# Attention heads laid out by DMAs instead of TensorE transposes, in a three-block transformer kernel

### What does this kernel compute?

```python
h = tok_block(x)                                     # A: embedding, single-head attention, MLP, two whole-sequence norms
h = h + causal_attention(layernorm(h), W_qkv, W_proj)   # B: 12 heads, softmax under a causal mask
h = h + ffn_block(layernorm(h), ...)                 # C:
#   logits = x @ w_router.T; probs = softmax(logits); each of 4 experts takes its 128 best tokens of 256
#   y = layernorm(x); per expert: h = (y * in_mask) @ w1.T + b1      (768 hidden + 576 query/key/value channels)
#   x_attn = attention(q, k, v) (12 heads); x_mlp = gelu(hidden)
#   o = concat(x_mlp, x_attn) @ w2.T + b2, gated and masked per expert; out = x + o[:192] + o[192:]
```

### Which lines change?

The columns of the query and key weights are regrouped on the host, and the projections are taken with channels on partitions (`front_heads`), for the next item, at the end of a step. ScalarE writes the high halves of all queries and keys as one tile `HI`, VectorE the low halves as `LO`. Twelve DMAs per item, issued by SyncE, spread them over the rows of `QT`; they replace the 24 transposes and their copies. The maxima go to a small tile `MX`; two transposes, one copy and two DMAs put them into row 63 of each head, in place of 12 transposes and a copy. Between the chunks of the second scores the step now holds the second layer (`back_fc2`), block B's projection, and the router with its transposes. The second layer of an ffn item stood behind the first scores, and the first half of the next item stood between the chunks. GpSimd stages the next ffn item behind the gating of the last one, and the inputs of an item are prepared one step earlier, with three buffers `xT`.

Cut to its core, in the order SyncE, GpSimd, ScalarE, VectorE, TensorE, host:

```diff
         XS = two("XS", [P, HALVES, 4 * P], F16)
-        xT = two("xT", [P, 4, TOKENS], F16)
-        QS = two("QS", [P, HALVES, 2 * HEADS, SLOT], F16)
+        xT = [sb(f"xT{k}", [P, 4, TOKENS], F16) for k in range(3)]
+        HI = sb("HI", [P, HEADS // 4, TOKENS], F16)
+        LO = sb("LO", [P, HEADS // 4, TOKENS], F16)
+        MX = sb("MX", [P, HALVES, 2, PAIRS], F16)
+        MT = sb("MT", [HEADS, TOKENS], F16)
...
+            def transpose_x(g):
...
+                    sp.dma_start_transpose(xT[g % 3][:, :, h * P:(h + 1) * P], XS[g % 2][:, h, :]).then_inc(x_landed[g % 2].sem, 16)
+            def place_heads(g):
+                if g >= 2:
+                    S, n = at(g - 2)
+                    sp.wait_ge(S["s2"].sem, S["s2"].done(n))
+                def place(src, first, term, j):
+                    rows = slice(2 * HD * (2 * (first > 0) + j), 2 * HD * (2 * (first > 0) + j + 1))
+                    blocks = slice(first + PAIRS // 2 * j, first + PAIRS // 2 * (j + 1))
+                    sp.dma_start(QT[g % 2][term:P:TERMS, blocks, :], src[rows]).then_inc(heads_landed[j], 16)
+                sp.wait_ge(G["hi"].sem, G["hi"].done(g))
+                for j in range(2):
+                    for first, term in ((0, 0), (0, 1), (PAIRS, 0), (PAIRS, 2)):
+                        place(HI, first, term, j)
+                    if j == 0:
+                        sp.wait_ge(G["lo"].sem, G["lo"].done(g))
+                    for first, term in ((0, 2), (PAIRS, 1)):
+                        place(LO, first, term, j)
+            def place_maxima(g):
+                sp.wait_ge(G["mTs"].sem, G["mTs"].done(g))
+                for b in range(2):
+                    row = SLOT * (b + 1) - 1
+                    sp.dma_start(QT[g % 2][row:row + 1, 0:PAIRS, :], MT[PAIRS * b:PAIRS * (b + 1), :]).then_inc(maxima_landed, 16)
...
+            place_heads(0)
+            for j in range(ITEMS + 2):
+                for g in groups_at(2, j):
+                    rows_to_dram(g)
+                if j + 2 < SEQS:
+                    transpose_x(j + 2)
+                if 0 <= j - 5 < SEQS:
+                    rows_to_all(j - 5)
+                if SEQS <= j + 2 < ITEMS:
+                    transpose_x(j + 2)
+                if j < ITEMS:
+                    place_maxima(j)
+                if j + 1 < ITEMS:
+                    place_heads(j + 1)
+                if j >= SEQS + 2:
+                    store(j - SEQS - 2, j % 2)
...
                 if rows:
                     affine_rows(*rows)
-                if soon:
-                    stage_masked(pool, nc.gpsimd, *soon)
-                if last:
-                    n, s = last
+                if back:
+                    n, s = back
                     pool.wait_ge(S["zb"].sem, S["zb"].done(n))
...
+            def front_high(g):
+                act.wait_ge(G["qk"].sem, G["qk"].done(g))
+                if g:
+                    for k in range(2):
+                        act.wait_ge(heads_landed[k], 16 * PAIRS * g)
+                nc.scalar.activation(HI[:].rearrange("p a b -> p (a b)"), bank(1, 2)[:, 0:HEADS // 4 * TOKENS], ACT.Copy, scale=1 / WS).then_inc(G["hi"].sem, 1)
...
-            def front_qk(S, n, s):
...
-            def front_last_heads(S, n, s):
...
+            def causal_step(j, mid, back, last):
+                for g in groups_at(2, j):
                     choice_exp(g)
                 if mid:
                     exps(B_, CAUSAL2, *mid, (0, 1))
...
+                if last:
+                    rows_T(*last)
...
                 if mid:
                     raw_heads(B_, *mid)
+                front_high(j + 1)
+                front_v(j + 1)
...
+                exps(S, FULL, *mid, (0, 1))
+                if rows:
+                    rows_T(*rows)
...
+                exps(S, FULL, *mid, (2, 3, 4, 5))
...
+                if soon:
+                    front_high(soon)
+                    front_v(soon)
+                heads_T(S, *mid)
...
+            def front_low(g):
+                dve.wait_ge(G["hi"].sem, G["hi"].done(g))
+                nc.vector.scalar_tensor_tensor(LO[:].rearrange("p a b -> p (a b)"), bank(1, 2)[:, 0:HEADS // 4 * TOKENS], 1 / WS,
+                                               HI[:].rearrange("p a b -> p (a b)"), ALU.mult, ALU.subtract).then_inc(G["lo"].sem, 1)
...
-            def split_queries(S, n, s):
...
-            def split_keys(S, n, s):
...
-            def first_heads(S, n, s):
...
+                    if k == 0:
+                        dve.wait_ge(G["mT"].sem, G["mT"].done(number(S, n) - 1))
+                    dst = MX[:, h, :, h0 // 2:(h0 + nh) // 2]
...
-            def requeries(S, n, s):
...
+            def rows_of_maxima(g):
+                dve.wait_ge(G["mT"].sem, G["mT"].done(g))
+                if g:
+                    dve.wait_ge(maxima_landed, 32 * g)
+                nc.vector.tensor_copy(MT[:], bank(0).bitcast(F16)[0:HEADS, 0:TOKENS]).then_inc(G["mTs"].sem, 1)
...
                 if mid:
                     normalise(B_, *mid)
+                rows_of_maxima(j)
+                front_low(j + 1)
...
+            def front_heads(g):
+                W, col, passes = weights_of(g)
+                pe.wait_ge(x_landed[g % 2].sem, x_landed[g % 2].done(g - g % 2, 32))
+                for p in range(HEADS // 4):
+                    for i_, (kx, kw, K) in enumerate(passes):
+                        i = mm(bank(1, 2)[:, p * TOKENS:(p + 1) * TOKENS], W[0:K, kw, col + p * P:col + (p + 1) * P], xT[g % 3][0:K, kx, :],
+                               start=(i_ == 0), stop=(i_ == len(passes) - 1))
+                i.then_inc(G["qk"].sem, 1)
...
+            def front_values(g):
...
+                W, col, passes = weights_of(g)
                 for h in range(HALVES):
                     for i_, (kx, kw, K) in enumerate(passes):
...
-            def slots_T(dst, s, blocks):
...
-            def front_T(S, n, s):
...
+            def query_rows(s, h, K):
+                return QT[s][SLOT * (h % 2):SLOT * (h % 2) + K, h // 2]
+            def key_rows(s, h, K):
+                return QT[s][SLOT * (h % 2):SLOT * (h % 2) + K, PAIRS + h // 2]
...
                     half, h0, nh, w = chunks[k]
+                    g = number(S, n)
                     if k == 0:
+                        pe.wait_ge(heads_landed[0], 16 * PAIRS * (g + 1))
+                        pe.wait_ge(G["lo"].sem, G["lo"].done(g))
+                        pe.wait_ge(G["mTs"].sem, G["mTs"].done(g - 1))
                     if k == 1:
+                        pe.wait_ge(heads_landed[1], 16 * PAIRS * (g + 1))
+                        pe.wait_ge(G["vs"].sem, G["vs"].done(g))
...
-            def front_rT(S, n, s):
+            def front_maxima(S, n, s):
                 pe.wait_ge(S["max"].sem, S["max"].done(n))
-                slots_T(bank(1, 2).bitcast(F16), s, range(HEADS // 2)).then_inc(S["rT"].sem, 1)
+                for h in range(HALVES):
+                    i = nc.tensor.transpose(bank(0).bitcast(F16)[0:HEADS, h * P:(h + 1) * P], MX[:, h].rearrange("p a b -> p (a b)"), ident16[:])
+                i.then_inc(G["mT"].sem, 1)
             def mid_s2(S, chunks, n, s, ks):
                 for k in ks:
                     kt, h0, nh, w = chunks[k]
                     if k == 0:
-                        pe.wait_ge(S["rTs"].sem, S["rTs"].done(n))
+                        pe.wait_ge(maxima_landed, 32 * (number(S, n) + 1))
                     if k >= 2:
                         pe.wait_ge(S["exp"].sem, S["exp"].done(n, k - 1))
                     pair = 6 - 2 * (k % 2)
...
+            def turn_rows(n, s):
+                pe.wait_ge(G["mTs"].sem, G["mTs"].done(n + 2))
+                transposes(bank(0), x3[s], CH, B_["x3"], n, B_["x3T"])
...
+            def causal_step(j, S, chunks, new, mid, back, last):
                 causal = S is B_
+                if mid:
+                    n, s = mid
+                    if back:
+                        pe.wait_ge(B_["o2s"].sem, B_["o2s"].done(n - 1))
+                    mid_s2(B_, CAUSAL2, n, s, (0, 1))
+                if last:
+                    turn_rows(*last)
                 if back:
                     project(*back)
...
                 if mid:
                     mid_s2(B_, CAUSAL2, *mid, (2,))
...
+                    router(B_, *last)
+                if mid:
+                    mid_s2(B_, CAUSAL2, *mid, (3, 4))
                     n, s = mid
                     pe.wait_ge(B_["exp"].sem, B_["exp"].done(n, 4))
                     pe.wait_ge(B_["cut"].sem, B_["cut"].done(n, 1))
                     for g in (0, 1):
                         mid_pv(B_, n, s, P, g, (0,))
+                if last:
+                    n, s = last
+                    pe.wait_ge(B_["lgs"].sem, B_["lgs"].done(n))
+                front_s1(S, chunks, *new, (0,), causal)
                 if mid:
                     mid_pv(B_, *mid, P, 2, (0,))
+                if back:
```

(159 more changed lines are left out.)

423 lines of the change are left out of this document (106 added, 317 removed).

### What does the profiler show before the change?

One profiled execution on the slowest core, in us unless ns is written; L12 is line 12 of the kernel. 1 busy time (PEld: TensorE's weight loads), 2 busy tenths in 40 slices (PEclk: granted clock), 3 DMA queues, 4 the chain that ended last, 5 costly groups with the idle time before them and its releaser, 6 DMA issues.

```text
span 499.2 us, 10799 instructions
## 1 busy us (share of the span) xinstructions
PE 415.5 (83%) x4122; PEld 307.8 (62%) x4122; DVE 338.1 (68%) x774; ACT 262.7 (53%) x410; POOL 230.0 (46%) x391
## 2 busy tenths in 40 slices
PE   0999898885457889999999976878999999999794
PEld 0877687774444466566567554646767676776564
DVE  4016587688856768888888868668777877774500
ACT  1122555455324464674565452768494956749470
POOL 3733144446541624754764837082625436182323
PEclk9999998798667999999999979899999999999999
DMA  4963000001010001301111012020211112010001
GB/s 144 397 233 111 3 0 1 0 1 21 0 22 1 9 15 24 64 2 22 23 44 24 2 22 64 3 64 3 63 44 40 44 38 68 14 38 18 16 2 33
DMA packets 24950, 21.69 MB, mean 43 GB/s; under 512 B 18499, under 2 KB 22725, under 8 KB 24261
## 3 DMA queue, kind: packets, MB, share of 16 engines
q1 hardware_dynamic: 24132, 19.45, 13.2%
q0 software_dynamic: 768, 1.57, 0.9%
HBM read 15.21 MB, written 1.61 MB: 34 GB/s over the span
## 4 chain that ended last, share of the span: by engine, by line
PE 37%; ACT 9%; issue 8%; DVE 8%; POOL 7%; DMA 2%; SPq 1%; POOLq 0%; DVEq 0%; ACTq 0%
PE PS L1296 30%; ACT PT L774 4%; PE PS L1455 3%; PE PS L1530 2%; PE PS L1326 2%; DMA xT<-XS 2%; ACT QT L765 1%; ACT QS L753 1%; DVE QS L1079 1%; DVE QT L1105 1%; POOL PT L601 1%; DVE bsr L989 1%; POOL X L350 1%; SPq L447 1%; DVE ON L1128 1%
## 5 line engine op out<-in xcount | busy, mean ns | idle before, releaser
L1114 DVE TENSOR_REDUCE QS<-PS 128x4 f16<-128x1024 f32 (+2 forms) x88 | 100.6, 1179 | 28.5 <-PE PS L1296 27.2
L774 ACT ACTIVATE PT<-PS 128x1024 f32<-128x1024 f32 (+1 forms) x88 | 84.1, 990 | 26.6 <-PE PS L1296 26.6
L1296 PE MATMUL PS<-QT 64*128 64x256 f16 (+1 forms) x768 | 64.2, 266 | 9.5 <-ACT PT L774 3.7
L1296 PEld LDWEIGHTS PS<-QT 64*128 64x128 f16 x768 | 24.8, 95 | 47.3 <-issue 24.2
L1296 PE MATMUL PS<-PT,VA 128*32 128x256 f32 (+1 forms) x768 | 49.4, 360 | 3.0 <-POOL PT L601 2.8
L1455 PE MATMUL PS<-ident,QS 128*128 128x128 f16 x576 | 38.6, 223 | 12.2 <-DVE QS L1079 8.6
L524 POOL TENSOR_TENSOR rstd<-rv,half_neg 128x2 f32<-128x2 f32 x24 | 18.1, 755 | 59.9 <-DVE rv L997 59.1
L1455 PEld LDWEIGHTS PS<-ident,QS 128*128 128x128 f16 x576 | 34.3, 100 | 16.2 <-ACT QS L753 7.1
L601 POOL TENSOR_SCALAR_AFFINE_SELECT PT<-PT 128x1536 f32<-128x1536 f32 x16 | 25.4, 1588 | 35.0 <-ACT PT L774 34.9
L791 ACT COPY OT<-PS 96x512 f32<-96x512 f32 x16 | 9.3, 582 | 59.9 <-PE PS L1326 59.9
L671 ACT COPY PT<-PS 97x512 f32<-97x512 f32 x24 | 14.1, 586 | 47.5 <-PE PS L1326 37.5
(11 more groups left out here) (159 smaller groups left out, 918.8 us busy)
## 6 DMA issues: line engine op xcount, KB each, us to landing
w1c_raw<-route_rows SPq DMA_DIRECT2D x8, 512.0 KB, 3.6
fold<-in_fold_l SPq DMA_DIRECT2D x2, 1158.0 KB, 5.7
H<-in_w SPq DMA_DIRECT2D x1, 1536.0 KB, 15.3
out<-h SPq DMA_DIRECT2D x8, 192.0 KB, 2.1
fold<-in_w SPq DMA_DIRECT2D x1, 1344.0 KB, 5.8
fold<-in_fold_r SPq DMA_DIRECT2D x1, 1152.0 KB
w1c_raw<-in_w SPq DMA_DIRECT2D x1, 672.0 KB, 14.9
PT<-in_wqkv SPq DMA_DIRECT2D x1, 576.0 KB, 12.9
```

The lines of the kernel that those rows point to most:

```text
L774: nc.scalar.activation(dst, pair_view(6 - 2 * (k % 2), nh // 2, w), ACT.Exp, scale=SCALE).then_inc(S["exp"].sem, 1)
L1114: nc.vector.tensor_reduce(dst, pair_view(2 * (k % 2), nh // 2, w), AX.X, ALU.max, negate=True).then_inc(S["max"].sem, 1)
L1296: return nc.tensor.matmul(out, l, r, start=start, stop=stop, skip_group_check=free)
```

### How fast was the old version?

| | |
|---|---|
| time, median of 3 | 502.82 us (501.36 to 503.49) |
| the profiled execution's own time | 501.11 us |
| span of that execution | 499.2 us |
| mean granted TensorE clock, share of full speed | 0.947 |
| busy in the span: PE, DVE, ACT, POOL | 415.5, 338.1, 262.7, 230.0 us |
| PE busy in 190 to 230 us (causal steps) and 390 to 430 us (ffn steps) | 37.27 and 38.26 us |
| transposes of `QS`, PE, all 576 | 38.6 us busy, 12.2 us idle before them |
| a store of one sequence (`out<-h`), from issue to landing | 2.1 us |
| matching points of two causal steps in the chain of waits | 194.18 and 211.77 us |
| matching points of two ffn steps in the chain of waits | 384.78 and 406.69 us |

### What happened to the run time?

Slower: a run takes 5.8% more time than it did.

The changed kernel takes 537.14 us (median of four executions, 529.07 to 542.78) against 503.15 us: slower, ratio 1.0575, 95% interval 1.0476 to 1.0675.

A forecast was written before the change was run, and what follows sets the result against it. TensorE was taken to bound the attention steps; eight ffn and eight causal steps save 23 + 11 = 34 us, less 5 us given back for late staging: 29 us off 503, so 474 us, range 454 to 500.

The forecast's parts named there:

- 4.9 us leave the chain in each ffn step: TensorE's ffn-step chain loses splitting (1.7 us), 24 transposes (1.51), ScalarE's copy (1.01) and 12 transposes of the maxima (0.67).
- the three pieces of 3.2 us: Per step on the chain: head transposes 1.51 us, ScalarE's copy 1.01, transposes of the maxima 0.67.
- the floor of 19 us for an ffn step and 16.2 for a causal one: Estimated step times after the change, against 21.9 and 17.6 us; eight of each give 34 us gain.
- The forecast that the second scores hide the placing: Placing the high halves by DMA, about 8 us, mostly hides behind the previous item's second scores, six exponentials of 1.03 us.
- The issue: SyncE issuing the twelve placing DMAs: 0.43 us each, 5.2 us in all, then a landing of some 2 us.
- The 5 us given back for GpSimd's late staging: Taken off the gain: GpSimd stages an item late; its transposes (2.5 us on SyncE) can queue ahead of the maxima.
- The named way to 538 us: Bare chain maxima, DMA, second scores, held up by staging's transposes: 4 us more per step, 16 steps; slower 0.15.

### Why was the prediction wrong?

The prediction was 474 us, a gain of 29; the kernel lost 34 us by the medians (503.15 to 537.14 us) and 29 us by the ratio (1.0575, interval 1.0476 to 1.0675).

**The main cause is the new order of the steps, not the layout by DMA.** With every laying-out DMA and its waits taken from the changed kernel it still took 530.8 us. The old order with all but 4 of its 36 transposes per item, and most of their copies, left out took 490.7 us, with the same TensorE work at full speed (266 us after the first 150 us, against 261). The two orders so differ by some 40 us. The way the projections are evacuated differs between these two kernels as well. No run measured its share by itself, but TensorE, in the changed kernel without the DMAs, waited for these copies only 0.6 us.

**What the order does.** Before, the next projections and the transposes ran between the chunks of the second scores, while ScalarE took exponentials and GpSimd cut the mask. After, the projections stand at the end of a step, and in the causal steps only the short products of the router and of the output projection stand between the chunks. In step 1 the mask came at nearly the same time in both kernels; TensorE waited 0.28 us for it before, with projections and transposes ahead of it, and 5.05 us after. Over the whole kernel TensorE waits for the mask 13.3 us (before 2.8), for exponentials 10.3 (5.8), and for the copies of an item's attention outputs out of PSUM, turned (`OT`) 10.2 (1.5) and raw (`OR`) 8.1 (0.4). Without the layout DMAs these waits were 13.3, 9.4, 11.7 and 7.9 us. From 150 us on its idle time rose from 42 to 86 us. Around such waits the granted clock fell to 1.2 GHz, in one causal step right behind a wait of 1.41 us for the mask; the loss to it rose from 9 to 43 us (without the layout DMAs, in an execution of 528.9 us, idle time 81 and loss 36 us). Idle time and loss together have grown by more than the 35 us of TensorE work saved. The Trainium skill, page "TensorE: Matmul & The Clock Gate", section "A second HAM failure mode: psum-queue depth-cycling", reports a kernel in which frequent micro-idling between groups of matmuls made the clock swing between its two levels; the trace agrees, with a wait of 1.41 us followed by a clock of 0.50. In the next causal step the clock stayed at 1.00 behind a wait of 1.26 us for the mask, so the wait alone does not settle it.

**Step of the prediction that failed first: "4.9 us leave the chain in each ffn step".** Pieces on the chain of waits (splitting the projections, turning them, copying them out, turning the queries again) were counted as gain. The turning did lie on the chain, but beside it ran exponentials that ended nearly as late. Taking the transposes and copies out of the old order, with nothing added, brought 12.9 us in all, not the 51 us that the three pieces of 3.2 us in 16 steps would be (1.7 us of the 4.9, the splitting, stayed in that kernel). An ffn step went from 21.9 to 20.4 us. So even at no cost these pieces had less than half of the forecast gain of 29 us in them.

**Second: the floor of 19 us for an ffn step and 16.2 for a causal one.** The prediction had added the exponentials (6.2 us), the maxima (7.4), the projections (2.4), the last maximum and one copy. By size this step weighs more: it put the cost of the new order at nothing. The last four ffn steps took 21.8 to 23.5 us. From the second scores to the copy `OR` one took 14.4 us, as before (14.3), and TensorE was busy all that time, which no term of the sum was for. Behind it the copy (0.81), the transposes of the outputs (0.87), the last maximum (1.23), the projections (2.6 us at full clock, 4.25 in a step at half clock) and the last copies follow in series, 7.4 to 9 us against 7.6 before. The sum had the projections, the last maximum and one copy of these, and left the other links out. In causal steps the floor was nearly met once, 17.0 us in a step with the clock at 1.00; the others from the second on took 20 to 27 us, against 17 to 19 before, where the sum had no clock below full speed, no wait for the mask, and no ranks and weight preparation ahead of the maxima.

**The share of the DMAs.** The forecast that the second scores hide the placing was right: half of these DMAs, and none for the maxima, left the time at 536.5 us, and without any of them it was 530.8, which is 6 us less by the medians and 1 us by the ratios (1.0554 against 1.0575). The issue was mis-sized, 0.61 us each instead of 0.43, without effect. The 5 us given back for GpSimd's late staging were about right: TensorE waited 4.3 us for the maxima's DMA. This holds for this order alone: with the weight preparation and VectorE's ranks moved forward TensorE waited 13.8 us for that DMA.

**The named way to 538 us hit the number by luck and missed the reason.** It put the loss on a bare chain of maxima, DMA and second scores; in this order that chain is worth no more than the 6 us that all the DMAs brought.

**What stays open.** How much the half clock costs by itself. Extra matmuls put into TensorE's waits, which brought the loss from 43 to 26 us, gave 540.0 us, no gain; some 250 of them in the kernel with three positions moved gave 533.5 us against 536.2, within the intervals. And which position of the order costs most: no run put the projections back between the chunks of the second scores, and the changes of order that were tried brought no gain. Moving the third second-score chunk and the first first-score chunk forward gave 537.3 us; moving the weight preparation and the ranks too gave 536.2 us, with the new wait of 13.8 us for the maxima's DMA.

### What carries over to other kernels?

Work that stands on the chain of waits is a gain only down to the next chain beside it: leave it out of the old kernel, with nothing in its place, and see what is left, before building its replacement. Work that filled an engine's waits for others turns into idle time when it is taken away, and on TensorE it turned here into half clock as well, unless the waits go too. When a change swaps a layout and an order together, cost the order by itself: list for each wait what will run beside it.

### What did the runs show of the hardware that was not expected?

The time varied more in the kernel whose clock swung: the changed kernel's executions span 529 to 543 us (2.6%), the kernel before 501.4 to 503.5 beside it, and at most 501.5 to 508.6 (1.4%) beside the other runs. The granted clock fell to 0.50 without a long pause: in the causal step shown it came behind waits of 0.73 to 1.41 us with work between them. And matmuls put into such waits were nearly free: 39 us more of full-speed work (301 us against 262) left the kernel 3 us longer by the medians (540.0 us against 537.1) and 7 us by the ratios.
